# An adjacency product with layer norm, one core: the first 20 tiles of column group 0 reordered, tile 6 in idle scratch, x loaded in ten parts

## The chip, the cores and the metric

One core of a Trainium2 chip runs the whole program in one launch. The metric is the device time in microseconds (us), the median of a few executions. TensorE is called PE below, VectorE DVE, ScalarE ACT, GpSimd POOL, and SyncE SP. Here SP issues every transfer.

## What is computed

`x` is 8192 x 128 and `adj` 8192 x 8192, both float32. With h the layer norm of x after a relu, the output is x plus the mean of h over each column of adj:

```python
def _L0_gnn_ref(X, H):
    msg = jnp.matmul(H.T, X)
    inv_deg = 1.0 / H.sum(axis=0)
    inv_deg = jnp.where(jnp.isinf(inv_deg), 0.0, inv_deg)
    return msg * inv_deg[:, None]
h = jnp.maximum(_layernorm(x, axis=-1), 0.0)
x = x + _L0_gnn_ref(h, adj)
```

## The kernel before

**Tiling.** adj is cut into four column groups g of 2048 columns and 64 row tiles t of 128 rows, so 256 tiles of 1 MiB, each read once. For each tile PE multiplies the tile's 128 rows of h with its 2048 columns and adds the result into PSUM over all 64 t. The tiles of a group are numbered as HEAD = 4 tiles (0 to 3, `i` is None) and ten iterations `i` of RAW = 6 tiles k: tile 4 + 6i + k. So chunk 0 is tiles 4 to 9, chunk 1 is 10 to 15, chunk 2 is 16 to 21. The prediction speaks of "tile n" with this number, in group 0.

**One tile of group 0.** Its last 6 blocks of 128 columns ("whole") are multiplied as float32 (L856). Its first 10 blocks ("split") are cut in two: ACT rounds them into `adj_hi` (`round_adj`, L378), DVE subtracts to get `adj_lo` (`split_adj`, L631), and PE multiplies hi and lo with the halves of h in `h_fixed` (L880: six products with hi, three with lo). `h_fixed` is copied by ACT (`fix_h`, L383) from `h_all`. The columns of the tile are also added up for the degrees: 2 blocks by POOL (L295), 8 blocks by DVE (`add_degrees`, L649, into PSUM). Rings: six raw tiles (`adj_raw`), three hi, lo and h tiles.

**The layer norm** lives in group 0 only, beside the products. For chunks 0 and 1 DVE takes statistics (L581, L587), POOL the power -1/2 and the shift (L302, L305, `chunk_scale`), ACT normalises with relu (`normalise`, L363) and rounds (`round_h`, L370), DVE subtracts (`chunk_h_lo`, L615). From chunk 2 on ACT sums rows (`sum_rows`, L346) and squares (`sum_squares`, L354) instead. `fix_h` of a chunk's tiles needs the subtraction.

**What sets the order.** Nothing is scheduled automatically: each engine runs its list as it is written, and semaphores hold it. SP issues loads in the order written; the load of tile n into a slot waits until the tile 6 before has been multiplied (`multiplied`) and both of its degree sums are taken (`deg_added`, `pool_added`). From chunk 2 on (`first_iteration`) ACT rounds tile 16 and then tile 17 before it copies `h_fixed` of tile 16; that copy therefore waits for the landing of tile 17.

## Time and profile before

| what | us |
|---|---|
| median of 3 runs | 792.51 (792.27 to 792.83) |
| the profiled execution | 792.61 |
| its span, first to last instruction | 790.8 |
| PE busy | 783.2 |
| DVE busy | 762.0 |
| POOL busy | 557.9 |
| ACT busy | 524.8 |
| 272.63 MB read from HBM | 350 GB/s over the span |

The profile is of one execution: a page of sums, and a trace that can be asked for the timeline of an engine, for what it waited for, and for one line's instructions. 1.8 us of the execution's time lie outside the span. A row of a timeline gives the start from the span's beginning, the duration, the engine, the line of the kernel, the operation, what it writes and reads, and in brackets how long the engine had stood idle and what ended that. Instructions overlap a little on an engine, so what one costs in a row of others is the distance between two starts, not its duration. The clock granted to PE is 1.00 from the start to the end of the products.

### The profile page before, as it was taken

What the parts mean: (1) busy time and instruction counts of PE and PEld (TensorE: products, weight loads), DVE (VectorE), ACT (ScalarE), POOL (GpSimd) and SP (SyncE); (2) the same over time, 40 slices, a digit from 0 to 9 for tenths busy, and PEclk for the clock granted to TensorE, in tenths of its full rate; (3) what the DMA queues carried; (4) which work ended last, traced back from release to release, by engine and by line L of the source; (5) the groups of instructions that cost most, each with busy time, mean ns of one, the idle gap of its engine ahead of it and who ended that gap; (6) DMA issues with size and microseconds to landing.
All of it is one profiled execution on the core that took longest, in us unless ns stands there. A gap on an engine that the chain in (4) does not pass through costs nothing.

```text
span 790.8 us, 14894 instructions
## 1 busy us (share of the span) xinstructions
PE 783.2 (99%) x4728; PEld 689.9 (87%) x4728; DVE 762.0 (96%) x687; ACT 524.8 (66%) x858; POOL 557.9 (71%) x285
## 2 busy tenths in 40 slices
PE   9999999999999999999999999999999999999998
PEld 7888999999888888888888888888888888888886
DVE  7999989888999999999999999999999999999998
ACT  5899988886665556566576656655667655665562
POOL 4433333332386889999959669999996768999994
PEclk9999999999999999999999999999999999999999
DMA  9999999999999999999999999999999999999991
GB/s 354 388 404 412 385 358 348 334 342 345 329 348 336 356 374 361 354 365 365 363 340 343 336 333 402 356 363 353 360 370 335 342 343 350 398 368 360 352 345 54
DMA packets 51825, 277.27 MB, mean 351 GB/s; under 512 B 4368, under 2 KB 18448, under 8 KB 19024
## 3 DMA queue, kind: packets, MB, share of 16 engines
q1 hardware_dynamic: 51792, 276.84, 95.3%
q8 instruction: 19, 0.31, 0.1%
q14 instruction: 14, 0.11, 0.0%
HBM read 272.63 MB, written 4.19 MB: 350 GB/s over the span
## 4 chain that ended last, share of the span: by engine, by line
PE 85%; DVE 7%; issue 3%; DMA 3%; ACT 1%; SPq 0%; POOL 0%; DVEq 0%; ACTq 0%
PE sums L880 56%; PE sums L856 28%; DVE sums L649 3%; DMA adj_raw<-in_adj_dram 3%; DVE adj_lo L631 2%; DVE x_sb L673 1%; PE sums L922 1%; PE sums L937 0%; SPq L220 0%; DMA x_sb<-in_x_dram 0%; ACT adj_hi L378 0%; ACT h_all L363 0%; ACT h_all L346 0%; ACT h_fixed L383 0%; DVE stats L581 0%
## 5 line engine op out<-in xcount | busy, mean ns | idle before, releaser
L295 POOL TENSOR_TENSOR deg_pool<-deg_pool,adj_raw 128x512 f32<-128x512 f32 (+1 forms) x252 | 531.0, 2107 | 207.3 <-DVE adj_lo L631 120.4
L378 ACT ACTIVATE adj_hi<-adj_raw 128x1536 fp32r<-128x1536 f32 (+1 forms) x256 | 366.9, 1433 | 244.3 <-PE sums L880 233.4
L631 DVE TENSOR_TENSOR adj_lo<-adj_raw,adj_hi 128x1536 fp32r<-128x1536 f32 (+1 forms) x256 | 437.2, 1708 | 20.7 <-ACT adj_hi L378 18.6
L880 PE MATMUL sums<-adj_hi,h_fixed 128*128 128x512 f32 (+1 forms) x1536 | 411.3, 401 | 1.4 <-ACT h_fixed L383 1.3
L856 PEld LDWEIGHTS sums<-h_all,adj_raw 128*128 128x128 f32 x2304 | 291.9, 191 | 19.3 <-issue 0.8
L880 PEld LDWEIGHTS sums<-adj_hi,h_fixed 128*128 128x128 f32 x1536 | 265.5, 189 | 44.4 <-ACT h_fixed L383 1.3
L649 DVE TENSOR_TENSOR sums<-adj_raw,sums 128x1024 f32<-128x1024 f32 x248 | 302.2, 1219 | 0.1
L856 PE MATMUL sums<-h_all,adj_raw 128*128 (+1 forms) x2304 | 298.6, 275 | 0.5 <-DMA adj_raw<-in_adj_dram 0.3
L880 PE MATMUL sums<-adj_lo,h_fixed 128*128 128x512 f32 (+1 forms) x768 | 212.0, 383 | 0.3
L880 PEld LDWEIGHTS sums<-adj_lo,h_fixed 128*128 128x128 f32 x768 | 139.8, 188 | 30.3 <-DVE adj_lo L631 1.8
L383 ACT ACTIVATE h_fixed<-h_all 128x256 fp32r (+1 forms) x254 | 101.3, 402 | 0.0
L363 ACT ACTIVATE h_all<-x_sb,shift,rstd 128x128 f32<-128x128 f32 (+1 forms) x60 | 24.4, 480 | 1.4 <-POOL shift L305 1.4
L302 POOL TENSOR_TENSOR rstd<-var_eps,minus_half 128x6 f32<-128x6 f32 x10 | 14.5, 1452 | 5.7 <-DVE var_eps L597 5.7
L354 ACT ACTIVATE h_all<-x_sb,neg_mean (+1 forms) x48 | 18.5, 388 | 0.0
L346 ACT ACTIVATE h_all<-x_sb (+1 forms) x48 | 14.1, 295 | 0.0
L673 DVE SCALAR_TENSOR_TENSOR x_sb<-sums,inv_used,x_sb 128x128 f32<-128x128 f32 x50 | 13.9, 340 | 0.1
L408 ACT ACTIVATE split_sums<-sums 128x512 f32<-128x512 f32 (+1 forms) x12 | 6.3, 580 | 7.9 <-PE sums L880 7.9
L937 PE MATMUL sums<-identity,split_sums 128*128 128x128 f32 x46 | 11.1, 274 | 0.3 <-ACT split_sums L408 0.2
L420 ACT ACTIVATE deg_seen<-sums 128x128 f32<-128x128 f32 x34 | 8.9, 277 | 3.3 <-PE sums L922 3.3
L615 DVE TENSOR_TENSOR h_all<-h_all,h_rounded 128x768 f32<-128x768 f32 (+1 forms) x10 | 9.5, 950 | 0.0
L346 ACT ACTIVATION_READ_ACCUMULATOR h_all<-x_sb 128x1 f32 x48 | 9.0, 188 | 0.0
L354 ACT ACTIVATION_READ_ACCUMULATOR h_all<-x_sb,neg_mean 128x1 f32 x48 | 9.0, 188 | 0.0
(48 smaller groups left out, 104.7 us busy)
## 6 DMA issues: line engine op xcount, KB each, us to landing
adj_raw<-in_adj_dram SPq DMA_DIRECT2D x256, 1024.0 KB, 5.8
out_dram<-x_sb SPq DMA_DIRECT2D x3, 1024.0 KB, 8.6
x_sb<-in_x_dram SPq DMA_DIRECT2D x2, 768.0 KB, 9.7
x_sb<-in_x_dram SPq DMA_DIRECT2D x3, 384.0 KB, 12.6
out_dram<-x_sb SPq DMA_DIRECT2D x6, 128.0 KB, 1.9
x_sb<-in_x_dram SPq DMA_DIRECT2D x1, 256.0 KB, 2.8
out_dram<-x_sb SPq DMA_DIRECT2D x1, 256.0 KB, 2.4
x_sb<-in_x_dram SPq DMA_DIRECT2D x1, 0.5 KB, 9.5
```

Source lines behind the costliest of these rows:

```text
L295: nc.gpsimd.tensor_tensor(part, part, adj_cols, ALU.add).then_inc(pool_added, 1)
L302: nc.gpsimd.tensor_tensor(rstd[:, :], var_eps[:, :], minus_half[:, :], ALU.pow).then_inc(rstd_ready, 1)
L346: last = nc.scalar.activation(h_all[:, t0 + k, 0:D], x_sb[:, t0 + k, :], ACT.Copy, accum_out=row_sum[:, k:k + 1])
L354: last = nc.scalar.activation(h_all[:, t0 + k, 0:D], x_sb[:, t0 + k, :], ACT.Square, bias=neg_mean[:, k:k + 1], accum_out=square_sum[:, k: ...
L363: last = nc.scalar.activation(h_all[:, t0 + k, 0:D], x_sb[:, t0 + k, :], ACT.Relu, bias=shift[:, k:k + 1], scale=rstd[:, k:k + 1])
L378: nc.scalar.activation(adj_hi[:, s, 0:split_cols(g)], adj_raw[:, slot(g, i, k, RAW), 0:split_cols(g)], ACT.Copy).then_inc(hi_ready, 1)
L383: nc.scalar.activation(h_fixed[:, slot(g, i, k, RING), :, :], h_parts[:, tile_of(i, k), :, 0:D], ACT.Copy).then_inc(fixed_ready, 1)
L631: nc.vector.tensor_tensor(adj_lo[:, s, 0:cols], adj_raw[:, raw, 0:cols], adj_hi[:, s, 0:cols].bitcast(F32), ALU.subtract).then_inc(lo_read ...
L649: nc.vector.tensor_tensor(part, adj_cols, part, ALU.add).then_inc(deg_added, 1)
L673: return nc.vector.scalar_tensor_tensor(out=x_sb[:, rows, :], in0=total, scalar=inv_used[:, b:b + 1], in1=x_sb[:, rows, :], op0=ALU.mult, ...
L856: mm = nc.tensor.matmul(sums[:, WHOLE_BANK0 + j // PER_BANK[g], w:w + SUM_W], adj_raw[:, raw, c:c + P], h_all[:, t, 0:SUM_W], start=first ...
L880: mm = nc.tensor.matmul(sums[:, SPLIT_BANK0 + b, 0:w], weights, moving[:, s, c:c + w], start=first and p == 0, stop=last and p == 2, skip_ ...
```

## The change

- **Transfers.** x comes in ten parts of 2, 2, 6, 6, 6, 6, 6, 6, 12 and 12 tiles instead of seven of 4, 6, 6, 6, 12, 12 and 18, each nearer to its use. Tile 6 of group 0 is loaded into `scratch`, a buffer that later holds `split_sums` and `deg_seen`, without a wait; tiles 7 to 12 then take the slots of tiles 0 to 5 (a distance of 7), and from tile 13 on the distance is 6 again. All slots of later tiles move by one.
- **Degrees.** Tile 0's degree columns are copied into PSUM by ACT, not by DVE.
- **Layer norm.** For chunks 0 and 1 statistics, scale, normalising, rounding and subtraction go in halves of 3 tiles, with semaphores of their own (`half_*`), and PE waits per half. In the head, the second pair of tiles is taken after the first.
- **Order.** The written lists of DVE, ACT and POOL differ up to tile 19. ACT squares chunk 2 in iteration 1 instead of at the end of iteration 0, and chunk 3 in one piece at its end. `first_iteration`, from tile 16 on, is as it was. PE's list of products is as it was.

SP's first loads, before. `x_sb` is x, `adj_raw` the ring; "x3" is three loads:

```order
L234 DMA x_sb<-in_x_dram 128x4x128
L220 DMA adj_raw<-in_adj_dram 128x2048
L234 DMA x_sb<-in_x_dram 128x6x128
L220 DMA adj_raw<-in_adj_dram 128x2048 x3
L234 DMA x_sb<-in_x_dram 128x6x128
L220 DMA adj_raw<-in_adj_dram 128x2048 x2
L234 DMA x_sb<-in_x_dram 128x6x128
L220 DMA adj_raw<-in_adj_dram 128x2048 x4
L234 DMA x_sb<-in_x_dram 128x12x128
L220 DMA adj_raw<-in_adj_dram 128x2048 x6
L234 DMA x_sb<-in_x_dram 128x12x128
```

And of the change, from the load of tile 2 to tile 16:

```order
L262 DMA adj_raw<-in_adj_dram 128x2048 x4
L280 DMA x_sb<-in_x_dram 128x6x128
L262 DMA scratch<-in_adj_dram 128x2048
L280 DMA x_sb<-in_x_dram 128x6x128
L262 DMA adj_raw<-in_adj_dram 128x2048 x4
L280 DMA x_sb<-in_x_dram 128x6x128
L262 DMA adj_raw<-in_adj_dram 128x2048 x3
L280 DMA x_sb<-in_x_dram 128x6x128
L262 DMA adj_raw<-in_adj_dram 128x2048 x3
```

Ahead of tile 16 stand 46 tiles of x before and 34 in the change; ahead of tiles 7, 8 and 9 it is 22 both times.

DVE around the split of tile 10, before. The first row is the split of tile 9, the pair in the third the degree sums of tiles 7 and 8:

```order
L631 TENSOR_TENSOR adj_lo<-adj_raw,adj_hi 128x1280
L615 TENSOR_TENSOR h_all<-h_all,h_rounded 128x6x128
L649 TENSOR_TENSOR sums<-adj_raw,sums 128x1024 x2
L609 TENSOR_SCALAR var_eps<-square_sum 128x6
L631 TENSOR_TENSOR adj_lo<-adj_raw,adj_hi 128x1280
```

And of the change, again from the split of tile 9:

```order
L735 TENSOR_TENSOR adj_lo<-adj_raw,adj_hi 128x1280
L719 TENSOR_TENSOR h_all<-h_all,h_rounded 128x3x128
L753 TENSOR_TENSOR sums<-scratch,sums 128x1024
L735 TENSOR_TENSOR adj_lo<-adj_raw,adj_hi 128x1280
L719 TENSOR_TENSOR h_all<-h_all,h_rounded 128x3x128
L753 TENSOR_TENSOR sums<-adj_raw,sums 128x1024
L735 TENSOR_TENSOR adj_lo<-adj_raw,adj_hi 128x1280
```

The degree sum of tile 7 (the last L753) stood ahead of tile 10's split and now stands behind it.

ACT in the change from the rounding of tile 13 to the loop that starts with tile 16:

```order
L462 ACTIVATE adj_hi<-adj_raw 128x1280
L467 ACTIVATE h_fixed<-h_all 128x256
L445 ACTIVATE h_all<-x_sb,shift,rstd 128x128 x3
L462 ACTIVATE adj_hi<-adj_raw 128x1280
L467 ACTIVATE h_fixed<-h_all 128x256
L445 ACTIVATE h_all<-x_sb,shift,rstd 128x128 x3
L454 ACTIVATE h_rounded<-h_all 128x768
L462 ACTIVATE adj_hi<-adj_raw 128x1280
L467 ACTIVATE h_fixed<-h_all 128x256
L436 ACTIVATE h_all,square_sum<-x_sb,neg_mean 128x128 x6
L619 UNCONDITIONAL_BRANCH
```

Before, the last row ahead of the branch was three squares there and three ahead of tile 15's rounding. The core of the diff:

```diff
-    x_parts = [0, HEAD] + [HEAD + RAW * n for n in (1, 2, 3, 5, 7, ITERS)]
-    stretches = [(2, 3), (3, 5), (5, ITERS - 2)]
-    x_stretches = [(2, 4), (4, ITERS)]
+    x_parts = [0, HALF, HEAD] + [HEAD + RAW * n for n in (1, 2, 3, 4, 5, 6, 8, ITERS)]
+    stretches = [(2, 3), (3, 4), (4, 6), (6, ITERS - 2)]
+    x_stretches = [(3, 5), (5, ITERS)]
...
+        scratch = sb("scratch", [P, GROUP_COLS])
+        split_sums = scratch[:, 0:MAX_COLS]
+        deg_seen = scratch[:, MAX_COLS:GROUP_COLS].rearrange("p (j c) -> p j c", c=P)
...
+        def is_extra(g, i, k):
+            return g == 0 and isinstance(i, int) and tile_of(i, k) == EXTRA
+        def raw_slot(g, i, k):
+            return slot(g, i, k, RAW) if ahead_of_extra(g, i, k) else (slot(g, i, k, RAW) - 1) % RAW
...
             def reload(g, i, k0, k1):
                 for k in range(k0, k1):
-                    wait_back(sp, multiplied, g, i, k, RAW)
-                    wait_back(sp, deg_added, g, i, k, RAW)
-                    wait_back(sp, pool_added, g, i, k, RAW)
+                    if not ahead_of_extra(g, i, k) and not is_extra(g, i, k):
+                        first_round = g == 0 and isinstance(i, int) and tile_of(i, k) <= EXTRA + RAW
+                        back = RAW + 1 if first_round else RAW
+                        wait_back(sp, multiplied, g, i, k, back)
+                        wait_back(sp, deg_added, g, i, k, back)
+                        wait_back(sp, pool_added, g, i, k, back)
                     load_adj(g, i, k)
...
+            def round_half(c, n):
+                t0, places = chunk_tiles(c)[0], half_places(n)
+                wait_half(act, half_relu_ready, relu_chunks, c, n)
+                nc.scalar.activation(h_rounded[:, places, :],
+                                     h_all[:, t0 + places.start:t0 + places.stop, 0:D],
+                                     ACT.Copy).then_inc(rounded_ready if n else half_rounded_ready, 1)
...
             def iteration_0():
                 for k in range(RAW):
+                    round_and_fix_half(0, k)
+                    if k == 1:
+                        normalise_half(0, 1)
+                        round_half(0, 1)
+                    if k == 2:
+                        act.wait_ge(x_landed[4], 16)
+                        sum_rows(2, 0, RAW // 2)
+                    if k == 3:
+                        sum_rows(2, RAW // 2, RAW)
+                    if k == 4:
+                        normalise_half(1, 0)
+                        round_half(1, 0)
+                    if k == 5:
+                        normalise_half(1, 1)
+                        round_half(1, 1)
...
             round_adj(0, None, 0)
+            nc.scalar.activation(degree_sums(0), raw_tile(0, None, 0, pool_cols(0), split_cols(0)),
+                                 ACT.Copy).then_inc(deg_added, 1)
...
-            normalise(0, 0, RAW // 2)
             round_and_fix(0, None, 3)
-            normalise(0, RAW // 2, RAW)
-            act.wait_ge(relu_ready, 2)
-            round_h(0)
+            normalise_half(0, 0)
+            round_half(0, 0)
```

## Rows read from the trace of the kernel before

**Rows 1.** The page, part 1: busy us, share of the span, count of instructions.
```profile
...
PE 783.2 (99%) x4728; PEld 689.9 (87%) x4728; DVE 762.0 (96%) x687; ACT 524.8 (66%) x858; POOL 557.9 (71%) x285
```

**Rows 2.** Timeline of TensorE, 0 to 30 us: start, duration, what, idle time before.
```profile
...
1.57 4.85 PE L964 MATMUL sums<-identity 128*128 128x128 f32 x28 [1.57 <-POOL identity L311]
6.46 1.58 PE L856 MATMUL sums<-h_all,adj_raw 128*128 128x129 f32 x12
```

**Rows 3.** Timeline of TensorE, 55 to 85 us: tiles 16, 17 and 18.
```profile
...
58.82 1.58 PE L856 MATMUL sums<-h_all,adj_raw 128*128 x12
61.53 1.43 PE L880 MATMUL sums<-adj_hi,h_fixed 128*128 128x512 f32 x6 [1.13 <-ACT h_fixed L383]
...
63.38 1.50 PE L856 MATMUL sums<-h_all,adj_raw 128*128 x12
...
66.46 1.50 PE L856 MATMUL sums<-h_all,adj_raw 128*128 x12
```

**Rows 4.** Timeline of ScalarE, 0 to 62 us: waits on landings, and one of each step.
```profile
...
10.10 1.27 ACT L378 ACTIVATE adj_hi<-adj_raw 128x1280 fp32r<-128x1280 f32 x1 [1.95 <-DMA adj_raw<-in_adj_dram]
12.59 1.28 ACT L378 ACTIVATE adj_hi<-adj_raw 128x1280 fp32r<-128x1280 f32 x1 [1.22 <-DMA adj_raw<-in_adj_dram]
...
20.62 1.27 ACT L378 ACTIVATE adj_hi<-adj_raw 128x1280 fp32r<-128x1280 f32 x1 [0.33 <-DMA adj_raw<-in_adj_dram]
...
23.03 1.27 ACT L378 ACTIVATE adj_hi<-adj_raw 128x1280 fp32r<-128x1280 f32 x1 [0.83 <-DMA adj_raw<-in_adj_dram]
...
26.80 1.27 ACT L378 ACTIVATE adj_hi<-adj_raw 128x1280 fp32r<-128x1280 f32 x1 [1.32 <-DMA adj_raw<-in_adj_dram]
...
29.44 1.26 ACT L378 ACTIVATE adj_hi<-adj_raw 128x1280 fp32r<-128x1280 f32 x1
30.60 0.40 ACT L383 ACTIVATE h_fixed<-h_all 128x256 fp32r<-128x256 f32 x1
30.91 1.25 ACT L363 ACTIVATE h_all<-x_sb,shift,rstd 128x128 f32<-128x128 f32 x3
...
52.43 0.84 ACT L370 ACTIVATE h_rounded<-h_all 128x768 fp32r<-128x768 f32 x1
53.18 0.39 ACT L354 ACTIVATE h_all<-x_sb,neg_mean 128x128 f32<-128x128 f32 x1
...
58.55 0.29 ACT L346 ACTIVATE h_all<-x_sb 128x128 f32<-128x128 f32 x1
...
59.90 1.27 ACT L378 ACTIVATE adj_hi<-adj_raw 128x1280 fp32r<-128x1280 f32 x1 [0.39 <-issue]
```

**Rows 5.** Load instructions issued from 25 to 26 us (that of tile 8).
```profile
L220 SPq DMA_DIRECT2D adj_raw<-in_adj_dram x1: 328/328/328, 25.3 to 25.3; - x1
DMA to landing us min/median/max: 6.7/6.7/6.7
```

**Rows 6.** Load instructions issued from 39 to 41 us (that of tile 13).
```profile
L220 SPq DMA_DIRECT2D adj_raw<-in_adj_dram x1: 327/327/327, 40.0 to 40.0; - x1
DMA to landing us min/median/max: 7.0/7.0/7.0
```

**Rows 7.** The adjacency loads of the whole run: issue to landing.
```profile
DMA to landing us min/median/max: 4.6/5.8/16.9
```

**Rows 8.** Timeline of VectorE, 0 to 62 us.
```profile
...
36.44 1.49 DVE L631 TENSOR_TENSOR adj_lo<-adj_raw,adj_hi 128x1280 fp32r<-128x1280 f32 x1 [0.38 <-ACT adj_hi L378]
37.85 0.95 DVE L615 TENSOR_TENSOR h_all<-h_all,h_rounded 128x768 f32<-128x768 f32 x1
38.72 2.48 DVE L649 TENSOR_TENSOR sums<-adj_raw,sums 128x1024 f32<-128x1024 f32 x2
```

**Rows 9.** Timeline of GpSimd, 0 to 62 us: the two steps of a chunk's scale.
```profile
...
43.54 1.33 POOL L302 TENSOR_TENSOR rstd<-var_eps,minus_half 128x6 f32<-128x6 f32 x1
44.95 0.31 POOL L305 TENSOR_TENSOR shift<-neg_mean,rstd 128x6 f32<-128x6 f32 x1
```

**Rows 10.** DMA queues from 18 to 20 us: packets, MB, share of 16 engines.
```profile
q8 instruction: 1, 0.02, 3.4%
```

More of the change, by code:

```diff
@@ L192, in wait_scale, with wait_half, half_places @@
             eng.wait_ge(semaphore, i + 1)
+        def wait_half(eng, first_ready, ready, c, n):
+            if n == 0:
+                eng.wait_ge(first_ready, c + 1)
+            else:
+                eng.wait_ge(ready[0], c + 1 + ready[1])
+        var_chunks, rstd_chunks, shift_chunks = (var_ready, 0), (rstd_ready, 0), (shift_ready, 0)
+        relu_chunks, rounded_chunks, h_chunks = (relu_ready, 1), (rounded_ready, 1), (h_ready, 1)
+        def half_places(n):
+            return slice(n * RAW // 2, (n + 1) * RAW // 2)
         def wait_fixed(eng, g, i, k):
@@ L285, in add_degrees @@
                 else:
[L286 removed]
+                    wait_landed(pool, g, i, k)
                     wait_back(pool, deg_added, g, i, k, 1)
@@ L313, in _, with head_rstd @@
                                     channel_multiplier=1).then_inc(ones_set, 1)
-            for n in range(2):
+            def head_rstd(n):
                 half = slice(n * HALF, (n + 1) * HALF)
@@ L318, in _ @@
                                         ALU.pow).then_inc(head_rstd_ready, 1)
+            head_rstd(0)
             add_degrees(0, None, 0)
-            chunk_scale(0)
-            for k in range(1, HEAD):
-                add_degrees(0, None, k)
-                if k == HEAD - 1:
-                    chunk_scale(1)
+            head_rstd(1)
+            add_degrees(0, None, 1)
+            half_scale(0, 0)
+            add_degrees(0, None, 2)
+            add_degrees(0, None, 3)
+            half_scale(0, 1)
+            add_degrees(0, 0, 0)
+            add_degrees(0, 0, 1)
+            add_degrees(0, 0, 2)
+            half_scale(1, 0)
+            add_degrees(0, 0, 3)
+            half_scale(1, 1)
+            add_degrees(0, 0, 4)
+            add_degrees(0, 0, 5)
             for k in range(RAW):
-                add_degrees(0, 0, k)
-            with pool.Fori(1, ITERS - 1) as i:
+                add_degrees(0, 1, k)
+                if k == 2:
+                    chunk_scale(2)
+            with pool.Fori(2, ITERS - 1) as i:
                 for k in range(RAW):
@@ L366, in normalise @@
                     last.then_inc(relu_ready, 1)
+                elif i < 2:
+                    last.then_inc(half_relu_ready, 1)
             def round_h(i):
@@ L617, in chunk_h_lo, with half_h_lo @@
                                         h_rounded[:, 0:n, :].bitcast(F32), ALU.subtract).then_inc(h_ready, 1)
+            def half_h_lo(c, n):
+                t0, places = chunk_tiles(c)[0], half_places(n)
+                tiles = slice(t0 + places.start, t0 + places.stop)
+                wait_half(dve, half_rounded_ready, rounded_chunks, c, n)
+                nc.vector.tensor_tensor(h_all[:, tiles, SUM_W:SUM_W + D], h_all[:, tiles, 0:D],
+                                        h_rounded[:, places, :].bitcast(F32),
+                                        ALU.subtract).then_inc(h_ready if n else half_h_ready, 1)
             def second_half_lo():
@@ L625, in split_adj @@
             def split_adj(g, i, k):
-                s, raw = slot(g, i, k, RING), slot(g, i, k, RAW)
+                s = slot(g, i, k, RING)
                 dve.wait_ge(hi_ready, unit(g, i, k) + 1)
@@ L804, in _ @@
             add_degrees(0, 2, 1)
+            split_adj(0, 2, 3)
             add_degrees(0, 2, 2)
-            for k in range(3, RAW):
-                split_adj(0, 2, k)
-                add_degrees(0, 2, k)
-                if k == 4:
-                    chunk_h_lo(3)
+            split_adj(0, 2, 4)
+            chunk_h_lo(3)
+            add_degrees(0, 2, 3)
+            split_adj(0, 2, 5)
+            add_degrees(0, 2, 4)
+            add_degrees(0, 2, 5)
             with dve.Fori(3, ITERS - 2) as i:
@@ L851, in multiply_whole @@
                     pe.wait_ge(whole_copied, g)
-                raw, t = slot(g, i, k, RAW), tile_of(i, k)
+                t = tile_of(i, k)
                 for j in range(WHOLE[g]):
@@ L893, in multiply @@
                         wait_chunk(pe, relu_ready, None)
+                elif g == 0 and isinstance(i, int) and i < 2:
+                    if k % (RAW // 2) == 0:
+                        wait_half(pe, half_relu_ready, relu_chunks, i, k // (RAW // 2))
                 elif g == 0 and k == 0:
```

210 lines of the change are left out of this document (120 added, 90 removed).

## The prediction

> **What bounds the kernel now.** I read the busy shares first: PE is busy for 99% of the span, so only the places where PE is late matter [rows 1]. Then PE's timeline. PE works through its warm-up products until 6.42 and starts the first real tile at 6.46 [rows 2]; one tile then takes 3.08 where nothing is late, the distance from tile 17's start to tile 18's [rows 3]. From 6.46 to tile 17's start at 63.38 are 56.92 us for 17 tiles; at 3.08 they would be 52.4. So the first 17 tiles lose 4.5 us in all, and that is all that a new order of them can give back. One piece is large: tile 16 starts at 58.82 and tile 17 at 63.38, 4.56 instead of 3.08. PE stood idle there until `h_fixed` came from ACT [rows 3]. The rest, 3.0 us, is spread over tiles 0 to 15.
>
> Next ACT's timeline, to see what makes it late. Until 27 us ACT waits again and again for a landing [rows 4]: the loads come one behind the other, 2.49 apart (10.10 to 12.59) or 2.41 (20.62 to 23.03), and 3.77 where 6 tiles of x lie between (23.03 to 26.80). So 1 MiB costs 2.45 and 6 tiles of x about 1.3 of a queue that is never empty. Tile 16's stall is one such landing: ACT rounds tile 17 at 59.90, and only then copies `h_fixed` of tile 16, ready at 61.5.
>
> **The early tiles: a gain that doesn't last.** The head of DVE gets a smaller first part of x, but PE's start is held by the warm-up, so it stays at 6.46: 0. The next loads carry less x ahead of them: 4 tiles instead of 10 ahead of tile 1 (1.3 earlier), 10 instead of 16 ahead of tile 4. That takes away most of the 3.0 us. The loads of tiles 7, 8 and 9 have 22 tiles of x ahead of them before and after, so they land when they did; tile 8 at 25.3 + 6.7 = 32.0 [rows 5]. The early load of tile 6 gives nothing of its own: the queue was full when it was issued before. PE comes some 1.3 us earlier to tile 10. The copy of tile 0's degrees by ACT is not in the trace: 1024 elements lie between 768 (0.75) and 1280 (1.16) [rows 4], so 0.95, or 1.2 if it costs what DVE's add does; ACT waits for tile 1's landing behind it, 0.
>
> **Which is late at tile 16.** What counts is when ACT has copied `h_fixed` of tile 16, since that order hasn't changed. I follow ACT from 32.0, tile 8's landing, where its list has run dry. Prices are distances between starts [rows 4]: rounding a tile 1.16, `h_fixed` 0.31, together 1.47; three normalisings 1.16; rounding h of 6 tiles 0.75, of 3 tiles 0.45 (between 0.31 for 256 elements and 0.75 for 768); a square 0.39, a row sum 0.29.
> Tiles 8 and 9, each with half of chunk 1: 2 x (1.47 + 1.16 + 0.45) = 6.2, to 38.2. Tiles 10 and 11, each with three squares: 2 x (1.47 + 1.17) = 5.3, to 43.5. Tile 12 and six row sums: 1.47 + 1.76, to 46.7. From here ACT would need tile 13.
>
> **The wait that the change makes longer.** The load of tile 13 needs tile 7's slot, and so tile 7's degree sum by DVE. Before, that sum was the first of the pair that starts at 38.72, and SP issued the load at 40.0, the moment that it ended [rows 6, 8]; it landed 7.0 later, at 47.0, held by the queue. Now the sum stands behind the split of tile 10 and a half subtraction. ACT has rounded tile 10 at 38.2 + 1.26 = 39.45; the split takes 1.41, the half subtraction 0.45 (half of 0.87), the sum 1.2 [rows 8]: 42.5. SP issues at 42.6. The shortest time from issue to landing of any load is 4.6 [rows 7], so tile 13 lands at 47.2 or later. The queue alone would have brought it at 45.7 (6 tiles of x fewer ahead than before, 47.0 - 1.3), so the queue runs empty for about 1.5 us. Behind it stand 6 tiles of x and tile 14: 47.2 + 1.3 + 2.45 = 51.0. SP's other waits don't matter as long as the queue still holds an earlier load when they end, which in DVE's new list I find so for tiles 7 to 12.
>
> ACT: tile 13 at 47.2, to 48.7. The scale of chunk 2 comes after DVE's split of tile 12, about 46.5, an add of POOL's and 1.4 + 0.3 [rows 9]: 49.0; normalising to 50.2. Tile 14 from 51.0: 1.47 + 1.16 + 0.1 + 0.75, to 54.5. Tile 15 and six squares: 1.47 + 2.34, to 58.3. Tile 16's rounding, three row sums, tile 17's rounding, the copy: 1.16 + 0.88 + 1.16 + 0.40, to 61.9, and PE goes on at 62.0. Tile 17 itself lands at about 59.8 to 60.1, just ahead of its rounding at 60.4. Before, PE went on at 61.53 [rows 3]: **0.5 us later**. The moved squares are the cause on ACT's side: from tile 10 to tile 16 its list is now 2.3 longer, all but as long as PE's tiles.
>
> **After tile 17** PE runs at its own pace as before, since the queue gains 3.08 - 2.45 = 0.6 us on it with each tile; the two parts of 12 tiles of x take 2.6 of that back each, as the parts of 12 and 18 did before. Loops, the other groups and the end are the same: 0. So the span is 790.8 + 0.5 = 791.3, the profiled execution 792.61 + 0.5 = **793.1**, against 792.51 for the median, which is 0.1 below it.
>
> **A rule about the parts of x.** Landings of loads in a full queue are 2.41 apart, though one load alone takes 4.6 from issue to landing [rows 4, 7]: the 2.1 or so that are not transfer lie beside the transfer ahead. The Trainium skill, DMA: Bandwidth & Descriptors, section Measured (HBM to SBUF), says that transfers should be batched to at least 1 MiB, and its Anatomy of one DMA that each pays about 2.0 us beside its bytes; by the two parts more ahead of tile 17 that would make 4.0 us. The sum above doesn't use it, and the trace speaks against it while the queue is full.
>
> **Rivals.**
> 1. ACT's list alone decides. If tile 7's sum comes early enough (DVE or ACT a little faster than I have it), tile 14 is there at 50.2 when ACT wants it, 0.8 earlier: PE goes on at 61.2, time 792.3. For it: the two times are close. Against: SP issued before in the same instant in which the sum ended.
> 2. The late DMA engine is gone. From 12.59 two loads and 6 tiles of x should end at 12.59 + 2 x 2.49 + 1.3 = 18.9 at tile 4, but it landed at 20.6 [rows 4]: 1.7 late. In that stretch the DMA engines also carried a packet of instructions [rows 10], and a landing waits for the slowest engine. Without it tile 8 lands at 30.3 and ACT's list begins 1.7 earlier: 793.1 - 1.7 = 791.4, and 790.6 together with rival 1. Against: PE's program is the same, so the packet should come again.
> 3. Slower: such a packet meets an engine that is already behind. Then tile 8 lands up to 1.7 later. ACT's slack there is about 0.4, so from 0.4 on every bit of it goes through tiles 8 to 17: 794.4 to 794.8. Against: before, the later packets did not add up.
> 4. Slower: each part of x pays its own 2.1 in series, two parts more ahead of tile 17: 4.2, time 797.3. Full queues speak against it.
> 5. The new order does nothing at all, since tile 16 waits for tile 17 as before: 792.6.
>
> **How the numbers follow.** Forecast 0.46, rival 1 0.20, rival 2 0.16, rival 3 0.14, rival 4 0.02, rival 5 0.02. 0.2% of 792.51 is 1.6 us, about what a measurement of this kernel can tell from no change. Faster by more (under 790.9) is three quarters of rival 2, which includes both together: 0.12. Slower by more (over 794.1) is 0.11 of rival 3 and rival 4: 0.13. The rest is 0.75. The range from 791.2 to 794.3 leaves out the far parts of rivals 2, 3 and 4; the forecast's own is 792.7 to 793.7.
>
> **What would show it.** Right: tile 16's rounding on ACT at 58 to 59, PE idle there longer than before (two waits, for `adj_hi` and for `h_fixed`), while tiles 1 to 15 come 0.5 to 1.5 earlier; the load of tile 13 issued after 42 and landed 4.6 to 4.8 later; ACT hardly idle from 32 to 46. Wrong: tile 8 landing before 31 or after 33, the load of tile 13 issued by 40.5, or PE at tile 17 before 62. Then the end moves by as much as tile 17 does; if it doesn't, something behind tile 17 has changed, which I hold to be nothing.

## The result, and the profile after

| | median us | executions | lowest to highest |
|---|---|---|---|
| before | 792.67 | 4 | 792.27 to 793.65 |
| after | 798.01 | 4 | 797.72 to 798.82 |

The ratio is 1.0069, with an interval of 1.0056 to 1.0081: the change makes the kernel 0.7% slower. I had forecast 793.1 and a range up to 794.3. The profiled execution of the changed kernel took 798.27, its span is 796.2 against 790.8: 5.4 longer. All rows of this section are of that execution, unless they are called rows of before.

The page's part 1, which answers to [rows 1]: PE has the same instructions and 2.0 more busy time, so 3.4 of the 5.4 are idle time and 2.0 are slower work (0.3 of it in the warm-up products ahead of the first tile, 5.15 instead of 4.85).

```profile
PE 785.2 (99%) x4728; PEld 691.9 (87%) x4728; DVE 762.5 (96%) x692; ACT 526.4 (66%) x861; POOL 561.3 (71%) x289
```

The start of each tile on PE (its first product), after less before, from PE's timelines:

| tile | 0 | 4 | 6 to 8 | 10 | 11 to 14 | 15 | 16 | 17 | 18 | 24 | 252 |
|---|---|---|---|---|---|---|---|---|---|---|---|
| us | +1.0 | 0.0 | -0.45 | -0.1 | -0.65 | -0.3 | +1.8 | +4.05 | +5.4 | +5.4 | +5.3 |

All but 0.35 is lost between the starts of tile 15 and tile 18, and nothing after them. PE's timeline there, against [rows 3] (L964 is L856 of before, L988 is L880, L462 and L467 are L378 and L383):

```profile
60.62 1.60 PE L964 MATMUL sums<-h_all,adj_raw 128*128 x12 [1.21 <-ACT adj_hi L462]
65.27 1.44 PE L988 MATMUL sums<-adj_hi,h_fixed 128*128 128x512 f32 x6 [3.05 <-ACT h_fixed L467]
66.54 1.09 PE L988 MATMUL sums<-adj_lo,h_fixed 128*128 128x512 f32 x3
67.43 2.78 PE L964 MATMUL sums<-h_all,adj_raw 128*128 x12
...
71.84 1.50 PE L964 MATMUL sums<-h_all,adj_raw 128*128 x12
```

The split products of tile 16 go on at 65.27 instead of 61.53: +3.74. From there to tile 17's start are 2.16 instead of 1.85, and tile 17 takes 4.41 (67.43 to 71.84) instead of 3.08: +0.31 and +1.33. The sum is 5.38, the whole difference. The second part, 0.31 + 1.33 = 1.64, is not a wait: PE is busy, and its twelve products of tile 17 take 2.78 instead of 1.50. The table by stretches says why. A row of it has the stretch and its length, then the busy time and the number of instructions of PE, PEld (PE's loading of weights), DVE, ACT and POOL, then PE's granted clock, the share of the DMA engines that is busy, and GB/s:

```profile
62.30:65.20 2.90, 0.00 (x0) 0.00 (x0) 1.09 (x2) 1.56 (x3) 2.07 (x3) 1.00 1.00 390
65.20:67.00 1.80, 1.74 (x8) 1.49 (x9) 1.80 (x2) 1.80 (x9) 0.49 (x1) 0.93 1.01 387
67.00:70.00 3.00, 3.00 (x15) 2.90 (x14) 2.97 (x4) 2.29 (x4) 0.24 (x1) 0.50 0.88 320
```

PE stands idle for 3.05 and goes on at 65.27; up to 67 the mean of its granted clock is 0.93, and then up to 70 it is 0.50, that is 1.2 instead of 2.4 GHz. The Trainium skill, TensorE: Matmul & The Clock Gate, section HAM oscillation, describes this pattern, a wait between products after which the next ones run cold; this trace agrees with it, 0.50 after a wait of 3.05.

**Why `h_fixed` of tile 16 is so late.** ACT's timeline, against [rows 4]:

```profile
32.08 1.27 ACT L462 ACTIVATE adj_hi<-adj_raw 128x1280 fp32r<-128x1280 f32 x1
...
38.45 1.26 ACT L462 ACTIVATE adj_hi<-adj_raw 128x1280 fp32r<-128x1280 f32 x1
...
48.11 1.27 ACT L462 ACTIVATE adj_hi<-adj_raw 128x1280 fp32r<-128x1280 f32 x1 [1.09 <-DMA adj_raw<-in_adj_dram]
...
51.91 1.27 ACT L462 ACTIVATE adj_hi<-adj_raw 128x1280 fp32r<-128x1280 f32 x1 [1.06 <-DMA adj_raw<-in_adj_dram]
...
59.21 1.25 ACT L462 ACTIVATE adj_hi<-adj_raw 128x1280 fp32r<-128x1280 f32 x1
...
63.64 1.27 ACT L462 ACTIVATE adj_hi<-adj_raw 128x1280 fp32r<-128x1280 f32 x1 [2.30 <-issue]
64.81 0.71 ACT L467 ACTIVATE h_fixed<-h_all 128x256 fp32r<-128x256 f32 x2
```

These are the roundings of tiles 8, 10, 13, 14, 16 and 17, and the copies of tiles 16 and 17 behind the last. ACT stands idle for 2.30 ahead of tile 17's rounding, which the profile puts down to nothing; it is the landing of tile 17. SP's load instructions for tile 13 and tile 17, against [rows 6]:

```profile
L262 SPq DMA_DIRECT2D adj_raw<-in_adj_dram x1: 328/328/328, 43.1 to 43.1; - x1
...
DMA to landing us min/median/max: 5.0/5.0/5.0
```

```profile
L262 SPq DMA_DIRECT2D adj_raw<-in_adj_dram x1: 327/327/327, 55.9 to 55.9; - x1
...
DMA to landing us min/median/max: 7.7/7.7/7.7
```

55.9 and 7.7 are 63.6, the moment in which ACT goes on. What the late load of tile 13 did to the queue is in the last two columns (DMA share, GB/s), first before, then after:

```profile
41.00:42.00 1.00, 0.97 (x7) 0.72 (x6) 1.00 (x3) 1.00 (x7) 0.00 (x0) 1.00 1.06 442
42.00:43.00 1.00, 0.95 (x5) 0.59 (x5) 1.00 (x2) 0.97 (x2) 0.16 (x1) 1.00 1.00 418
43.00:44.00 1.00, 1.00 (x9) 0.92 (x9) 1.00 (x2) 1.00 (x5) 1.00 (x2) 1.00 0.96 401
44.00:45.00 1.00, 1.00 (x11) 0.96 (x10) 1.00 (x1) 0.96 (x5) 0.92 (x2) 1.00 1.06 442
```

```profile
41.00:42.00 1.00, 1.00 (x7) 0.87 (x6) 1.00 (x3) 1.00 (x3) 0.49 (x1) 1.00 0.36 148
42.00:43.00 1.00, 1.00 (x8) 0.87 (x7) 1.00 (x2) 1.00 (x5) 0.50 (x1) 1.00 0.08 33
43.00:44.00 1.00, 1.00 (x13) 1.00 (x11) 1.00 (x2) 1.00 (x6) 0.00 (x0) 1.00 0.00 0
44.00:45.00 1.00, 1.00 (x8) 0.88 (x7) 1.00 (x2) 1.00 (x2) 0.49 (x1) 1.00 0.96 197
```

Before, 1.70 MB moved in these 4 us, after it 0.38 MB: 1.33 MB less, 3.1 us of a queue that moves 1 MiB in 2.45. The landings of tiles 12 and 13 are 4.9 apart (43.2 and 48.1), 2.5 more than in a full queue. DVE's timeline shows what both loads waited for, against [rows 8]:

```profile
41.82 1.22 DVE L753 TENSOR_TENSOR sums<-adj_raw,sums 128x1024 f32<-128x1024 f32 x1
...
53.21 1.49 DVE L735 TENSOR_TENSOR adj_lo<-adj_raw,adj_hi 128x1280 fp32r<-128x1280 f32 x1 [1.09 <-ACT adj_hi L462]
54.62 2.48 DVE L753 TENSOR_TENSOR sums<-adj_raw,sums 128x1024 f32<-128x1024 f32 x2
```

The first is tile 7's degree sum: it ends at 43.0, and tile 13's load is issued at 43.1. The pair holds the sums of tiles 11 and 12; tile 17 needs tile 11's, which is taken behind the split of tile 14, so behind tile 14's late landing, and ends at 55.8; tile 17's load is issued at 55.9. In the same way tile 16's load waits for tile 10's sum, which stands behind the split of tile 13, and goes out at 52.1. So the late tile 13 makes the loads of tiles 16 and 17 late in their turn.

**What the landings show.** When tile 17's load went out at 55.9, the queue had not run empty: tile 16's load (landed at 57.6) and six tiles of x (59.8) were still under way. The trace holds 16 landing events for each load; the kernel waits for all 16, and I take each for the share of one of the 16 DMA engines. The median of the 16 and the last of them:

| load of | before | changed | with the sums in step (below) |
|---|---|---|---|
| tile 13 | 45.2, 47.0 | 47.6, 48.1 | 45.8, 47.0 |
| tile 15 | 50.3, 52.3 | 53.9, 54.4 | 52.1, 53.2 |
| tile 16 | 55.4, 57.3 | 56.8, 57.6 | 54.7, 55.9 |
| the x behind it | (ahead of tile 16) | 58.0, 59.8 | 56.0, 57.2 |
| tile 17 | 57.9, 59.8 | 60.65, 63.6 | 58.45, 60.1 |

Against the kernel before, tile 17's median is 2.7 later, and the last event is another 1.0 further behind the median (2.9 instead of 1.9).

### The profile page after: what moved, and what is told of

Read it like the earlier page. It is cut to its first block, busy times and chain, and to the rows that moved or that the text cites. A ratio compares the mean times of both kernels' runs of the same rounds, so it can differ in the third digit from the quotient of the medians.

```text
span 796.2 us, 14871 instructions
## 1 busy us (share of the span) xinstructions
PE 785.2 (99%) x4728; PEld 691.9 (87%) x4728; DVE 762.5 (96%) x692; ACT 526.4 (66%) x861; POOL 561.3 (71%) x289
## 4 chain that ended last, share of the span: by engine, by line
PE 91%; DMA 3%; DVE 2%; issue 1%; SPq 1%; ACT 1%; DVEq 0%; ACTq 0%
PE sums L988 60%; PE sums L964 30%; DMA scratch<-in_adj_dram 2%; DMA adj_raw<-in_adj_dram 1%; DVE sums L753 1%; PE sums L1033 1%; DVE adj_lo L735 1%; PE sums L1048 1%; ACT adj_hi L462 1%; SPq L262 0%; DVE x_sb L777 0%; SPq L280 0%; DVE h_all L719 0%; DVE stats L678 0%; ACT h_all L428 0%
## 5 line engine op out<-in xcount | busy, mean ns | idle before, releaser
L462 ACT ACTIVATE adj_hi<-adj_raw 128x1536 fp32r<-128x1536 f32 (+1 forms) x255 | 365.6, 1434 | 248.9 <-PE sums L988 233.0
L988 PE MATMUL sums<-adj_hi,h_fixed 128*128 128x512 f32 (+1 forms) x1536 | 411.4, 401 | 3.4 <-ACT h_fixed L467 3.2
L964 PEld LDWEIGHTS sums<-h_all,adj_raw 128*128 128x128 f32 x2292 | 291.8, 192 | 20.8 <-issue 2.7
L988 PEld LDWEIGHTS sums<-adj_hi,h_fixed 128*128 128x128 f32 x1536 | 265.7, 189 | 46.4 <-ACT h_fixed L467 3.2
L753 DVE TENSOR_TENSOR sums<-adj_raw,sums 128x1024 f32<-128x1024 f32 x247 | 300.9, 1218 | 0.1
L964 PE MATMUL sums<-h_all,adj_raw 128*128 (+1 forms) x2292 | 298.4, 275 | 2.0 <-ACT adj_hi L462 1.2
L988 PE MATMUL sums<-adj_lo,h_fixed 128*128 128x512 f32 (+1 forms) x768 | 212.4, 383 | 0.1
L988 PEld LDWEIGHTS sums<-adj_lo,h_fixed 128*128 128x128 f32 x768 | 139.9, 188 | 30.2 <-DVE adj_lo L735 1.7
L467 ACT ACTIVATE h_fixed<-h_all 128x256 fp32r (+1 forms) x254 | 101.2, 402 | 0.0
L436 ACT ACTIVATE h_all<-x_sb,neg_mean 128x128 f32<-128x128 f32 (+1 forms) x48 | 18.5, 387 | 0.0
L428 ACT ACTIVATE h_all<-x_sb 128x128 f32<-128x128 f32 (+1 forms) x48 | 14.1, 295 | 0.0
L492 ACT ACTIVATE scratch<-sums 128x512 f32<-128x512 f32 (+1 forms) x12 | 6.3, 580 | 7.9 <-PE sums L988 7.9
L1048 PE MATMUL sums<-identity,scratch 128*128 128x128 f32 x46 | 11.1, 274 | 0.3 <-ACT scratch L492 0.2
L504 ACT ACTIVATE scratch<-sums 128x128 f32<-128x128 f32 x34 | 8.9, 276 | 3.3 <-PE sums L1033 3.3
L357 POOL TENSOR_TENSOR rstd<-var_eps,minus_half 128x6 f32<-128x6 f32 x8 | 10.7, 1332 | 0.0
L347 POOL COPY deg_pool<-adj_raw 128x512 f32<-128x512 f32 (+1 forms) x4 | 5.5, 1365 | 6.2 <-DVE adj_lo L735 5.6
```

What stands on the lines that cost most here:

```text
L428: last = nc.scalar.activation(h_all[:, t0 + k, 0:D], x_sb[:, t0 + k, :], ACT.Copy, accum_out=row_sum[:, k:k + 1])
L436: last = nc.scalar.activation(h_all[:, t0 + k, 0:D], x_sb[:, t0 + k, :], ACT.Square, bias=neg_mean[:, k:k + 1], accum_out=square_sum[:, k: ...
L462: nc.scalar.activation(adj_hi[:, s, 0:split_cols(g)], raw_tile(g, i, k, 0, split_cols(g)), ACT.Copy).then_inc(hi_ready, 1)
L467: nc.scalar.activation(h_fixed[:, slot(g, i, k, RING), :, :], h_parts[:, tile_of(i, k), :, 0:D], ACT.Copy).then_inc(fixed_ready, 1)
L753: nc.vector.tensor_tensor(part, adj_cols, part, ALU.add).then_inc(deg_added, 1)
L964: mm = nc.tensor.matmul(sums[:, WHOLE_BANK0 + j // PER_BANK[g], w:w + SUM_W], raw_tile(g, i, k, c, c + P), h_all[:, t, 0:SUM_W], start=fir ...
```

## Experiments

Each was timed beside the kernel before (median 792.4 each time). Tile numbers are those of group 0.

**Take away only the stall at tile 17, in the kernel before.** ACT copies `h_fixed` of tile 16 right behind its own rounding, in iteration 2:

```diff
                     round_adj(0, i, k)
-                    if k == 1:
+                    if k == 0 and early:
+                        wait_chunk(act, h_ready, i)
+                        fix_h(0, i, 0)
+                    if k == 1 and not early:
                         fix_h(0, i, 0)
```

> The kernel before with the same single edit. Theory: the 1.13 us of PE's idle time at tile 16 go, tile 17 starts at 61.9 instead of 63.38, the whole takes 791.2. Rival (the landing of tile 17 holds PE at tile 17 instead): 792.0 to 792.6.

Measured: 791.15 (790.88 to 792.59, 10 executions), ratio 0.9985 (0.9975 to 0.9994). Tile 17 starts 1.49 earlier and stays so to the end. **And make the stall longer, in the kernel before**: the copies of tiles 16 and 17 stand behind tile 18's rounding.

```diff
-                    if k == 1:
+                    if k == (2 if late else 1):
                         fix_h(0, i, 0)
-                    if k > 0:
+                    if late and k == 2:
+                        fix_h(0, i, 1)
+                    if k > (1 if late else 0):
                         fix_h(0, i, k)
```

> The kernel before with the copies of h_fixed of tiles 16 and 17 put behind the rounding of tile 18. It computes the same. That lengthens PE's idle time at tile 16 from 1.13 to about 3.6 us and changes nothing else. Theory (an idle time of that length halves PE's clock for a few us afterwards, as seen in the changed kernel): 2.5 of waiting plus 1.6 of slow products, 796.7. Rival (the clock fell for another reason): 2.5 alone, 795.1.

Measured: 796.84 (796.42 to 797.35, 4), ratio 1.0055 (1.0038 to 1.0072). PE's timeline, and the granted clock:

```profile
64.34 1.61 PE L882 MATMUL sums<-adj_hi,h_fixed 128*128 128x512 f32 x6 [3.42 <-ACT h_fixed L383]
...
66.81 2.48 PE L858 MATMUL sums<-h_all,adj_raw 128*128 x12
```

```profile
64.40:65.70 1.30, 1.30 (x6) 1.08 (x7) 1.30 (x2) 0.50 (x2) 0.00 (x0) 0.90 1.02 422
65.70:67.00 1.30, 1.30 (x6) 1.11 (x5) 1.27 (x2) 0.00 (x0) 0.73 (x1) 0.50 1.01 422
```

The same picture, in a kernel whose loads and list are those of before: 3.42 of idle, then the clock at 0.50. Tile 17 starts 3.43 later than before and tile 18 4.43 later, so the products of tile 17 lose 1.0; with the 0.6 that the last products of tile 16 lose, the clock costs 1.6 again (from the moment that PE goes on, 64.34, to tile 18's start are 6.55, against 4.93 before and 6.57 in the changed kernel). So the clock fell behind the idle stretch here too, though nothing but the copies had been moved.

**The same early copy in the changed kernel** (edit as in the first):

> The changed kernel with one thing more: ACT copies h_fixed of tile 16 right behind its rounding, not behind the rounding of tile 17. Theory (the loss is PE's wait for tile 17's landing at 63.56, and the half clock that follows the 3.05 us of idle time): PE idles about 1 us in place of 3.05 plus 1.21, its clock stays at 1.00, tile 18 starts at about 68 instead of 71.84, the whole takes about 794.1. Rival (the clock falls for another reason, such as the 1.2 us of idle time ahead of tile 16): 795.7. Rival (the loss lies in ACT's longer list): 797 to 798.

Measured: 796.25 (795.89 to 796.86, 4), ratio 1.0052 (1.0035 to 1.0068). Half a hit:

```profile
60.67 1.60 PE L967 MATMUL sums<-h_all,adj_raw 128*128 x12 [1.22 <-ACT adj_hi L462]
...
64.32 1.60 PE L967 MATMUL sums<-h_all,adj_raw 128*128 x12 [0.29 <-ACT adj_hi L462]
...
67.52 1.50 PE L967 MATMUL sums<-h_all,adj_raw 128*128 x12
```

The idle 3.05 is cut into pieces, the clock stays at 1.00, and tile 18 is 1.06 behind the kernel before instead of 5.4. But tile 23 is 3.0 behind: at tile 22 the same wait comes again (its `h_fixed` behind the rounding of tile 23), as PE is now closer behind loads that are still late. So the copy takes away the fall of the clock and a part of the waiting, and 3.0 stay with the late loads.

**Is it tile 7's sum?** In the changed kernel, tile 7's degree sum ahead of tile 10's split:

```diff
             add_degrees(0, 0, 2)
+            add_degrees(0, 0, 3)
             split_adj(0, 1, 0)
             half_h_lo(1, 1)
-            add_degrees(0, 0, 3)
```

> The changed kernel with one row of DVE's list moved: tile 7's degree sum stands ahead of the split of tile 10 instead of behind it and the half subtraction. Theory (the loss begins with the load of tile 13, issued at 43.10 when that sum ends, into an empty queue): the load is issued about 1.9 us earlier, at 41.2, tile 17 lands about 1.9 earlier (61.6 instead of 63.56), PE's idle time at tile 16 shrinks by as much, its clock doesn't fall, and the whole takes 794.5. Rival (tile 17's landing is late by the slow DMA engine alone, whose instruction packet comes when it comes): 797.5 to 798. Rival (ACT's list of six squares in a row decides): 798 or more, since PE waits for tile 10's split 0.3 longer.

Measured: 795.36 (795.07 to 798.21, 6), ratio 1.004 (1.0028 to 1.0053). The median gives back 2.65 of the 5.3. The profiled execution is the longest of the six, with 798.21 as long as the changed kernel, so its profile doesn't show what the median gained. SP's timeline in it:

```profile
41.91 0.43 SPq L280 DMA_DIRECT2D x_sb<-in_x_dram  x1
46.48 5.47 SPq L262 DMA_DIRECT2D adj_raw<-in_adj_dram  x3
```

Tile 13 is now issued ahead of 41.9 and lands at 47, but tile 14 waits until 46.48 (45.63 in the change), since tile 8's sum didn't move with tile 7's. The hole in the queue moved by one tile, and tile 17's load went out at 56.1. In this execution its 16 landing events have their median at 60.64 and their last at 63.6, as in the changed kernel; four of the other five executions took 795.1 to 795.4. The list was the same in all six, so up to 3 us hang on something besides the order of the sums; no profile of a shorter execution shows what.

**All sums from tile 7 on, each one split earlier:**

```diff
             split_adj(0, 0, 5)
+            add_degrees(0, 0, 2)
             half_h_lo(1, 0)
-            add_degrees(0, 0, 2)
+            add_degrees(0, 0, 3)
             split_adj(0, 1, 0)
             half_h_lo(1, 1)
-            add_degrees(0, 0, 3)
+            add_degrees(0, 0, 4)
             split_adj(0, 1, 1)
...
```

> The changed kernel with DVE's list from the split of tile 9 on rewritten so that every degree sum from tile 7 on stands one split earlier (tile 7's ahead of tile 10's split, 8's ahead of 11's, and so on), the half subtractions as they were. Theory: tile 13 is loaded at about 41.2 and tile 14 at about 43.9, so the queue is short for about 1.5 us once and not again; tile 17 lands at about 61, PE's clock doesn't fall, 793.5. Rival (moving the sums only moves the hole): 795 to 798, as with tile 7's sum alone.

Measured: 794.67 (794.07 to 795.34, 10), ratio 1.0027 (1.0017 to 1.0036).

```profile
41.27 0.33 SPq L262 DMA_DIRECT2D adj_raw<-in_adj_dram  x1
...
52.79 10.82 SPq L262 DMA_DIRECT2D adj_raw<-in_adj_dram  x4
```

```profile
60.70 1.60 PE L964 MATMUL sums<-h_all,adj_raw 128*128 x12 [1.51 <-ACT adj_hi L462]
62.95 1.43 PE L988 MATMUL sums<-adj_hi,h_fixed 128*128 128x512 f32 x6 [0.64 <-ACT h_fixed L467]
```

Tile 13 is issued at 41.3, tile 17 at 52.8 instead of 55.9, and lands 7.3 later, at 60.1, as I had forecast for the change. No wait is over 1.6, the clock stays at 1.00, and 3.3 of the 5.3 are back; the time lies between the two that I had expected. So the order of DVE's sums is most of the loss.

**The same by leaving work out:** the degree sums of tiles 4 to 12 by DVE take 128 of their 1024 columns (the rest of these degrees is missing).

```diff
+                if g == 0 and isinstance(i, int) and 4 <= tile_of(i, k) <= 12:
+                    part, adj_cols = part[:, 0:P], adj_cols[:, 0:P]
```

> The changed kernel in which DVE's degree sums of tiles 4 to 12 take 128 of their 1024 columns; 7/8 of those sums is left out. DVE's list keeps its order. Theory (tile 7's late degree sum empties the load queue, and all else follows): tile 13 is loaded by 41, about 2 us earlier, the queue runs empty for under 1 us, tile 17 lands at about 60, PE starts tile 17 at about 62, 792 in all. Rival (a DMA engine that falls behind by the instruction packet near 57 us): tile 17 lands after 62, 795 or more.

Measured: 794.39 (793.65 to 795.23, 9), ratio 1.002 (1.001 to 1.003). Less than expected: even with its sums nearly free, DVE reaches tile 7's behind tile 10's split, and the load goes out near 42. That miss, and PE's wait of 1.5 for tile 16's rounding in both of the last two, point to a second one: ACT stood idle for POOL's shift of chunk 2, 1.84 and 1.3.

**Two parts of the change by themselves.** The tile in scratch taken back (tile 6 goes into the ring, distance 6 throughout):

```diff
         def is_extra(g, i, k):
-            return g == 0 and isinstance(i, int) and tile_of(i, k) == EXTRA
+            return False
```

> The changed kernel with tile 6 loaded into the ring again, six tiles behind tile 0, as before the change. Theory (the free buffer gives nothing of its own, as the queue is full at tile 6, and tile 13 waits for tile 7's sum either way): tile 12 now waits for tile 6's sum too, the hole in the queue comes one tile earlier and is as long; 797.5 to 798.5. Rival (the distance of 7 is what keeps the queue full up to tile 12): 799.5 or more, by one degree sum and split more.

Measured: 799.1 (797.61 to 799.92, 3), ratio 1.0078 (1.0061 to 1.0095). About 1 slower than the change, though the intervals touch: the scratch tile does no harm. The kernel before with its later x in finer parts, as in the change (the loads are placed as there, and ACT sums the rows of chunk 3 in one piece):

```diff
-    x_parts = [0, HEAD] + [HEAD + RAW * n for n in (1, 2, 3, 5, 7, ITERS)]
+    x_parts = [0, HEAD] + [HEAD + RAW * n for n in (1, 2, 3, 4, 5, 6, 8, ITERS)]
```

> The kernel before with x's tiles 22 to 63 in parts of 6, 6, 6, 12 and 12 placed as in the change, nothing else (ACT sums chunk 3's rows in one piece). Theory: 6 tiles of x fewer ahead of tile 17's load, 1.3 us, of which the queue loses some again at tile 13, whose load is issued at 40.0 as before: tile 17 lands 0.5 to 1.3 earlier, 791.5 to 792.2. Rival (each part costs its fixed time): 794 or more.

Measured: 791.77 (791.27 to 795.95, 10), ratio 0.9994 (0.9979 to 1.001), and PE 0.72 ahead from tile 17 on. Ahead of tile 17 stand 7 parts of x instead of 6, and 40 tiles instead of 46. By rival 4 the part more costs 2.1 and the six tiles less give back 1.3, so PE would be 0.8 later; it is out.

**A second candidate: chunk 2's scale.** The change squares chunk 2 behind tiles 10 and 11 instead of behind tile 9. In the run with the sums in step ACT then has to wait for POOL's shift:

```profile
47.44 1.26 ACT L462 ACTIVATE adj_hi<-adj_raw 128x1280 fp32r<-128x1280 f32 x1
48.60 0.41 ACT L467 ACTIVATE h_fixed<-h_all 128x256 fp32r<-128x256 f32 x1
50.84 1.26 ACT L445 ACTIVATE h_all<-x_sb,shift,rstd 128x128 f32<-128x128 f32 x3 [1.84 <-POOL shift L360]
```

From tile 13's rounding to tile 16's, ACT's list is the same before and after (three normalisings twice, a rounding of h, six squares). It starts at 47.44 against 47.03 and, with 1.84 of idle, brings tile 16's rounding to 59.30 against 57.37. So first the scale one tile earlier, on top of the sums in step:

```diff
-            split_adj(0, 1, 2)
             variance(2)
+            split_adj(0, 1, 2)
             add_degrees(0, 1, 0)
...
                 add_degrees(0, 1, k)
-                if k == 2:
+                if k == 1:
                     chunk_scale(2)
```

> The changed kernel with every degree sum from tile 7 on one split earlier, as in the run before, and in addition the scale of chunk 2 one tile earlier: DVE takes its variance ahead of the split of tile 12, POOL its power and shift ahead of the degree add of tile 12. In the run before, ACT stood idle for 1.84 us for that shift (49.0 to 50.84), and PE then waited for tile 16's rounding. Theory: what is left of the loss once the loads are on time is ACT's list between tile 13 and tile 16, so ACT goes on at 50.7 (tile 14's landing) in normalising already done, 1.2 to 1.3 earlier, and PE comes to tile 17 within 0.3 of the kernel before: time 793.2 (792.6 to 793.7), PE's two waits at tile 16 together 0.8 to 1.2 instead of 2.4. Rival, that the landings of tiles 14 to 17 decide: 794.5, unchanged.

Measured: 794.54 (793.5 to 795.31, 9), ratio 1.0024 (1.0014 to 1.0034): unchanged, as the rival says. In its profile the shift is there at 49.6, but tile 14 lands at 52.3. **The same, and the early copies of tiles 16 and 22:**

> The same kernel, and ACT copies `h_fixed` of tiles 16 and 22 right behind their own rounding instead of behind that of the next tile. Theory: with loads and scale on time, ACT has rounded tile 16 at 59.1, PE waits there a last 0.3 to 0.5, and no longer for tile 17's landing: 791.4 (790.8 to 792.2), PE at tile 17 about 1.2 to 1.5 ahead of the kernel before. If the change loses time behind tile 17 by itself, the gain at tile 17 is there and the time stays above 792.4.

Measured: 793.41 (793.32 to 794.22, 11), ratio 1.0013 (1.0004 to 1.0022). PE is 0.46 behind at tile 17 and keeps that. The 1.1 gained are the copies'; the scale came no earlier than with the sums in step (50.76 against 50.81), and POOL's timeline shows it, with DVE's beside it (L738 is the split):

```profile
46.85 2.51 POOL L357 TENSOR_TENSOR rstd<-var_eps,minus_half 128x6 f32<-128x6 f32 x1 [0.47 <-DVE var_eps L708]
49.44 1.32 POOL L360 TENSOR_TENSOR shift<-neg_mean,rstd 128x6 f32<-128x6 f32 x1
```

```profile
46.69 1.48 DVE L738 TENSOR_TENSOR adj_lo<-adj_raw,adj_hi 128x1280 fp32r<-128x1280 f32 x1
48.09 1.22 DVE L756 TENSOR_TENSOR sums<-adj_raw,sums 128x1024 f32<-128x1024 f32 x1
49.22 1.48 DVE L738 TENSOR_TENSOR adj_lo<-adj_raw,adj_hi 128x1280 fp32r<-128x1280 f32 x1
```

The power began under a split and took 2.51 instead of 1.33 [rows 9]; the shift began under the next split and ended with it, at 50.76. **Then the squares of chunk 2 themselves earlier,** all six behind tile 10, on top of that:

```diff
-                    if k < 2:
-                        sum_squares(2, 3 * k, 3 * k + 3)
+                    if k == 0:
+                        sum_squares(2, 0, RAW)
...
             add_degrees(0, 0, 4)
+            variance(2)
             split_adj(0, 1, 1)
```

> The kernel of the run before (sums in step with the splits, scale early, copies of tiles 16 and 22 early), and the six squares of chunk 2 all behind tile 10's copy instead of three there and three behind tile 11's; DVE takes the variance ahead of the split of tile 11, POOL the power and shift ahead of tile 11's degree add. In the run before, POOL's power took 2.51 instead of 1.34 and its shift 1.32 instead of 0.2 to 0.5 beside DVE's back-to-back list, so the scale came no earlier and ACT stood idle for 1.85 again. Theory: this wait is all that is left of the loss at tile 16 (ACT's list from tile 13's rounding to tile 16's is the same as in the kernel before, 9.8 us, and it is 1.9 later). Then the shift is there by 48.2, ACT waits for tile 14's landing only, tile 16's rounding starts at 57.9 to 58.2, PE's wait for it shrinks from 1.5 to 0.1 to 0.4, PE is 0.7 to 1.0 ahead of the kernel before at tile 17, and the time is 791.6 (791.2 to 792.2). Rival, that landings of tiles 14 to 17 decide: 793.3, as before.

Measured: 792.7 (791.81 to 793.7, 11), ratio 1.0001 (0.9992 to 1.001). The median is 0.7 better, though the intervals overlap, and the best execution 1.5 better. In the profiled one (793.4) the shift is there at 48.1, as expected, but the landings take its place:

```profile
48.23 1.27 ACT L462 ACTIVATE adj_hi<-adj_raw 128x1280 fp32r<-128x1280 f32 x1 [0.84 <-DMA adj_raw<-in_adj_dram]
...
51.98 1.27 ACT L462 ACTIVATE adj_hi<-adj_raw 128x1280 fp32r<-128x1280 f32 x1 [1.02 <-DMA adj_raw<-in_adj_dram]
```

Theory and rival are both partly right: in the run before the shift held ACT (50.8), here the landing of tile 14 does (52.0), and either brings tile 16's rounding to 59.3. Of tile 14's 16 landing events the median is 49.5 and the last 52.0. That the scale costs anything is therefore not shown. Nor is the loss made good: the kernel before with the early copy alone took 791.15, about 1.5 less.

**A version that beats both kernels:** the kernel before with the early copy of tile 16 and the finer later parts of x.

> The kernel before with the copy of tile 16's `h_fixed` right behind its rounding and with the later parts of x cut finer, the two edits that were each run alone (1.5 us and 0.7 us earlier at tile 17). My theory: PE is late at tile 17 only because of the landing of tile 17, and the first edit takes that wait away; the second brings the same landing 0.7 earlier, which then frees nothing at tile 17. Time 791.0, as the first edit alone. The rival, that each edit removes a loss of its own, gives 790.3.

Measured: 791.02 (790.84 to 792.5, 11), ratio 0.998 (0.9971 to 0.9989). The early copy alone gave 791.15, so nearly all of it is that one line.

## Why the prediction was wrong

- **The first 17 tiles lose 4.5, one stall of it at tile 16.** Right as a reading of before, and taking that stall away gave 1.3 to 1.5.
- **PE's start stays at 6.46.** It was 7.49, waiting for tile 0's landing. Kernels with the old head showed +0.6 and +1.0 at tile 0 as well and had it back by tile 4. No cost.
- **The early tiles come 1.3 earlier up to tile 10.** They came 0.45 earlier at tiles 6 to 8 and 0.1 at tile 10. Too much for this execution; in the eight other profiles with the same head, tile 6 came 1.1 to 1.4 earlier. At tile 10 all nine lie within 0.4 of the kernel before, on either side, so the conclusion that nothing of it lasts holds.
- **ACT from 32.0 to 46.7.** 32.08, then tile 10 at 38.45 (I had 38.2) and idle from 47.0. Right; so rivals 2 and 3, where they place their effect at tile 8, did not occur.
- **The wait that the change makes longer.** The right wait: the sum ended at 43.0 (42.5), the load went out at 43.1 (42.6) and landed 5.0 later (4.6), so tile 13 came at 48.1 instead of 47.2. By the landings the hole in the queue was 2.5, not 1.5. Tiles 14, 15 and 16 were then each rounded 0.9 later than I had them: 51.9, 55.4 and 59.2, against 51.0, 54.5 and 58.3.
- **Tile 17 lands at 59.8 to 60.1: this is the step that failed.** It landed at 63.6, so ACT rounded it at 63.6 and not at 60.4: 3.2 of the 3.74. With the sums in step it landed at 60.1, so its lateness does come from the order of the sums. I had let the queue run full behind tile 13, with the rule that SP's waits don't matter as long as the queue holds an earlier load, tested for tiles 7 to 12 only. From tile 13's landing at 48.1 a full queue would bring tile 17 at 48.1 + 4 x 2.45 + 2 x 1.3 = 60.5. Of the 3.1 that are missing, 0.7 are in all DMA engines (their median went from 47.6 to 60.65, 13.1 instead of 12.4, and 0.5 of that came at tile 16): tile 16's load went out at 52.1, when tile 15's was still under way (54.4), and yet the queue ran low, against my rule:

```profile
53.00:54.00 1.00, 0.91 (x7) 0.70 (x7) 0.79 (x1) 1.00 (x4) 0.00 (x0) 1.00 0.93 229
```

  The other 2.4 are in the last landing event alone, 0.5 behind the median at tile 13 and 2.9 at tile 17. I had put an engine that falls behind at nothing between tile 13 and tile 17; as a rival I had it at tile 8 only.
- **"PE goes on at 62.0" and then runs at its own pace.** It went on at 65.3. The second term was missing altogether: I had taken the clock for 1.00 throughout, since before it is, and my forecast had PE idle for two short waits. A wait of 3.05 cost another 1.64, and the copy behind tile 18's rounding, in the kernel before, cost as much again behind a wait of 3.42.
- **After tile 17, 0.** Right: +5.4 at tile 18 and +5.3 at tile 252.
- **The moved squares.** I named them as a longer list of ACT's. The list between tiles 13 and 16 is no longer than before; what the move brings is that POOL's shift is ready late, up to 1.84; whether that costs time at the end is not shown. In the changed kernel the shift is there at 49.3, just ahead of its use, since tile 13 lands so late; ACT waits for it once the loads are on time.

Of the 4.9 by which the span is longer than forecast (5.4 instead of 0.5), 3.3 come before PE goes on at tile 16, nearly all through tile 17's landing, and 1.64 are the clock. Rival 3, a DMA engine that is already behind and meets a packet of instructions, had 1.7 as its price and tile 8 as its place; the real loss was a chain in DVE's list that I had half followed, with a late engine at its end.

**What stays open.** Why the slowest engine fell behind by 2.4. About 1.0 of it came between tile 16 and the x behind it, where a packet of instructions went through on one DMA engine:

```profile
q8 instruction: 1, 0.02, 6.3%
```

6.3% of 16 engines for 1 us is 1.0 of one engine. Another 1.1 came with tile 17 itself: packets of 8 KB took 0.31 in the median from 56 to 62, and the two longest 1.55 and 1.69, begun at 59.5 and 60.1. The profiles with tile 7's sum early and with the early copy in the changed kernel have such packets too (1.69 and 1.99, begun at 60.2); in those with the sums in step none took over 1.0 before tile 17 had landed. So the long packets go with the late loads in these profiles, but no run separates the two, and the execution times with tile 7's sum early suggest that they don't come every time. Open as well are the 1.5 by which the last version of the changed kernel stays behind the kernel before with the same early copy of tile 16.

## What to carry to other kernels

When a release (here a degree sum) moves behind another step in an engine's list, follow each load that waits for it, and then the loads whose own releases stand behind the steps of the tile that is now late (here three and four tiles later); test this through to the end of the rewritten list. That an earlier load is still under way is not enough: it was for tile 16's load, and the queue ran low. Where the forecast has a wait of 1 us on the bounding engine, ask what makes it 3, because behind a wait of 3 us PE's clock fell here, which cost another 1.6. Before a stretch is rewritten, try the one line at which the trace shows the stall: copying `h_fixed` of tile 16 behind its own rounding gave 1.3, the rewritten head lost 5.3.
